# The last pass of a graph kernel split into a gathering half and a scattering half

## The chip, the cores and the metric

One core of one Trainium2 chip. The metric is the device time of one execution in microseconds, the median of several runs.

## The reference, cut

Two layers over 100,000 nodes of 64 channels and 50,000 edges. The change lies in the second: a polynomial of degree 5 of a sparse matrix, whose six weights come out of a small network, and the layer norm behind it.

```python
x = _layernorm(x + _L0_gnn_ref(x, W, b, edge_index))     # edge layer, max over each target
# second layer
norm = deg_inv_sqrt[row] * deg_inv_sqrt[col]
result = coeffs[0] * x
tx = x
for k in range(1, 6):
    tx = segment_sum(norm[:, None] * tx[col], row, num_segments=N)
    result = result + coeffs[k] * tx
x = _layernorm(x + result)
```

## The kernel before

Edges stand in order of their target, in groups of 256 positions, four groups to a round. Horner's rule makes the polynomial: each of four gathering passes (H5, H4, H3, H2, nine rounds each) gathers two rows of 128 positions per group through GpSimd, mixes and weighs them on VectorE, turns them on TensorE, sums along the edges of a target with a scan on VectorE, turns them back and stores them. Beside that, ScalarE makes the dense result in each pass: the nodes without edges, loaded, scaled and stored in chunks of 20 columns (125 x 20 rows). The last pass gathers and sums for 25 rounds and, in the same loop, makes the layer norm of each position and scatters it to the output; then it goes through the other 24 rounds, which have no sums, with scatters alone. GpSimd issues all gathers and scatters in the order of the loop. A slot's next gather waits for its weighed rows, a scatter for the finished result. A barrier of all engines stands between the passes.

Of the kernel before, what the change touches and what calls it, by code (L numbers as in the profile page):

```python
# [34 lines left out]
P = 128  # L35
# [31 lines left out]
KD = 20  # L67
# [58 lines left out]
def build(nc, x, src, dst, W0, b0, W1, b1, W2, b2, out):  # L126
# [17 lines left out]
    with ExitStack() as keep:  # L144
# [11 lines left out]
        with nc.sbuf_tensor("cont", [C, NPOS], U8) as cont, ExitStack() as scope:  # L156
            def sb(name, shape, dt=FP32):
                return scope.enter_context(nc.sbuf_tensor(name, shape, dt))

            k.cont = cont  # L160
            k.to, k.nd = sb("to", [P, NT], U32), sb("nd_rec", [P, NT, 4])
            k.Ds, k.ends, k.M2u = sb("Ds", [P, NT]), sb("ends", [P, NT]), sb("M2u", [P, NT])
            k.mean2, k.M2n = sb("mean2", [NP, NC]), sb("M2n", [NP, NC])
            with nc.psum_tensor("sums", [KN, BANK], FP32) as k.sums_ps:
                edge_pass(nc, d, k)
                mixing(nc, d, k)
            sum_pass(nc, d, k, "H5", 5, gather=d.own, chunks=(0, 8))
            sum_pass(nc, d, k, "H4", 4, gather=d.tab[0], store=d.tab[1][:, 0:C], chunks=(8, 16))
            sum_pass(nc, d, k, "H3", 3, gather=d.tab[1], store=d.tab[0][:, 0:C], chunks=(16, 28))
            sum_pass(nc, d, k, "H2", 2, gather=d.tab[0], store=d.tab[1][:, 0:C], chunks=(28, NCH))  # L170
            last_pass(nc, d, k)
# [1289 lines left out]
def sum_pass(nc, d, k, name, coef, gather, chunks, store=None):  # L1461
# [5 lines left out]

    NS = 4
    first = coef == 5
    width = gather.shape[1]  # L1470
    with ExitStack() as scope:
# [17 lines left out]
        back = sb("back", [P, NS, HT, C])  # L1489
# [4 lines left out]
        node_in, node_made, node_away = slots("node_in", "node_made", "node_away")  # L1494
        blank = sem(f"blank_{name}")
        stores = [t[:, C:2 * C] for t in d.tab] if first else [store]
# [3 lines left out]
        def rounds(eng):  # L1500
            return eng.value_load(k.rounds[0:1, 0:1], min_val=2, max_val=ROUNDS)

        def rounds_more(eng):
            return eng.value_load(k.rounds[0:1, 1:2], min_val=1, max_val=ROUNDS - 1)
# [42 lines left out]
        def _(dve):  # L1547
            more = rounds_more(dve)
            dve.memset(sums[:, NS - 1, HPOS - 1:HPOS], 0.0).then_inc(blank, 1)
# [21 lines left out]

            def running_sum(i, s):
# [17 lines left out]
            if first:  # L1590
# [26 lines left out]
        def _(sp):  # L1617
            def load(i, s):
                before, = settle(sp, k, i)
                sp.wait_ge(back_ready[s], before)  # L1620
                sp.dma_start(own[:, s], position_rows(d.tab[0][:, C:2 * C], i, s)).then_inc(own_in[s], 16)
# [8 lines left out]
            if first:  # L1630
# [3 lines left out]
            landed, = settle(sp, k, n * leaves)  # L1634
            for s in range(NS):
                sp.wait_ge(away[s], landed)


def last_pass(nc, d, k):

# [4 lines left out]
    with ExitStack() as scope:  # L1645
# [3 lines left out]
        def ps(nm, shape):  # L1649
            return [scope.enter_context(nc.psum_tensor(f"{nm}{s}_L", shape, FP32)) for s in range(NS)]  # L1650

# [5 lines left out]
        at, to = sb("at", [P, NS, HT], U32), sb("to", [P, NS, HT], U32)  # L1657
        rows = sb("rows", [P, NS, HT, 3 * C])
        both_own = sb("own", [P, NS, HT, 2 * C])
        own, row = both_own[:, :, :, 0:C], both_own[:, :, :, C:2 * C]  # L1660
        near = sb("near", [P, NS, HT, C])
        weighed = sb("weighed", [P, NS, HT, C])
        Dk = sb("Dk", [P, NT])
        value, z = sb("value", [P, NS, HT, C]), sb("z", [P, NS, HT, C])
        sums = sb("sums", [C, NS, HPOS])
        ahead, y, res = sb("ahead", [P, NS, HT, C]), sb("y", [P, NS, HT, C]), sb("res", [P, NS, HT, C])
# [4 lines left out]
        zT, backT = ps("zT", [C, BANK]), ps("backT", [P, BANK])  # L1671
        at_ready, gathered, value_ready, z_ready, zT_done = slots("at_ready", "gathered", "value_ready", "z_ready", "zT_done")
        scanned, backT_done, own_in, ahead_ready = slots("scanned", "backT_done", "own_in", "ahead_ready")
        near_ready, weighed_ready = slots("near_ready", "weighed_ready")
        y_done, small, M2_done, std_done, shift_done = slots("y_done", "small", "M2_done", "std_done", "shift_done")
# [8 lines left out]
        def rounds_more(eng):  # L1684
            return eng.value_load(k.rounds[0:1, 3:4], min_val=1, max_val=ROUNDS - 1)

# [4 lines left out]
        def _(sp):  # L1691
            def load(i, s):
                before, = settle(sp, k, i)
                sp.wait_ge(y_done[s], before)
                sp.dma_start(both_own[:, s], position_rows(d.own, i, s)).then_inc(own_in[s], 16)

            n, end = rounds(sp), rounds_end(sp)
            with sp.Fori(0, n) as i:
                for s in range(NS):
                    load(i, s)  # L1700
            with sp.Fori(n, end) as i:
                for s in range(NS):
                    load(i, s)

        @block.gpsimd
        def _(pool):
            def gather_group(i, s):
                again, before = settle(pool, k, i + 1, i)
                pool.wait_ge(at_ready[s], again)
                pool.wait_ge(z_ready[s], before)  # L1710
                for j in range(HT):
                    pool.indirect_dma_start(  # L1712
                        out=rows[:, s, j, :], out_offset=None, in_=d.tab[1],
                        in_offset=bass.IndirectOffsetOnAxis(ap=at[:, s, j:j + 1], axis=0),
                    ).then_inc(gathered[s], 16)

            def scatter_group(i, s):
                again, = settle(pool, k, i + 1)
                pool.wait_ge(to_ready[s], again)
                pool.wait_ge(res_ready[s], again)  # L1720
                for j in range(HT):
                    pool.indirect_dma_start(  # L1722
                        out=d.out, out_offset=bass.IndirectOffsetOnAxis(ap=to[:, s, j:j + 1], axis=0),
                        in_=res[:, s, j, :], in_offset=None, bounds_check=N - 1, oob_is_err=False,
                    ).then_inc(away[s], 16)

            more, n, end = rounds_more(pool), rounds(pool), rounds_end(pool)
            staggered(pool, more, NS, (0, gather_group), (4, scatter_group))
            with pool.Fori(n, end) as i:
                for s in range(NS):  # L1730
                    scatter_group(i, s)
# [5 lines left out]
        def _(act):  # L1737
# [3 lines left out]

            def near_part(i, s):
                act.wait_ge(gathered[s], i * (HT * 16) + HT * 16)
                act.wait_ge(z_ready[s], i)
                for j in range(HT):
                    last = act.activation(near[:, s, j], rows[:, s, j, 2 * C:3 * C], ACT.Copy,
                                          scale=Dk[:, ds(i * (NS * HT) + (s * HT + j), 1)])
                last.then_inc(near_ready[s], 1)
# [14 lines left out]
            more, n, end = rounds_more(act), rounds(act), rounds_end(act)  # L1763
            act.wait_ge(blank, 3)
            staggered(act, more, NS, (1, near_part), (3, deviation), (4, target), (4, result))
            with act.Fori(n, end) as i:
# [7 lines left out]
        def _(dve):  # L1774
            more, n, end = rounds_more(dve), rounds(dve), rounds_end(dve)
            dve.memset(sums[:, NS - 1, HPOS - 1:HPOS], 0.0).then_inc(blank, 1)
            used = ROUNDS * NS * HT
            dve.memset(Dc[:, used:], 0.0)
            dve.tensor_scalar(Dc[:, 0:used], k.Ds[:, 0:used], k.coef[:, 1:2], None, ALU.mult).then_inc(blank, 1)
            dve.tensor_scalar(Dk[:, 0:used], k.nd[:, 0:used, 0], k.coef[:, 1:2], None, ALU.mult).then_inc(blank, 1)  # L1780
            dve.wait_ge(blank, 3)

            def fetch(i, s):
                dve.wait_ge(gathered[s], i * (HT * 16))
                dve.tensor_copy(at[:, s], k.nd[:, position_tiles(i, s), 1]).then_inc(at_ready[s], 1)

            def mix(i, s):
                dve.wait_ge(gathered[s], i * (HT * 16) + HT * 16)
                dve.wait_ge(z_ready[s], i)
                dve.scalar_tensor_tensor(value[:, s], rows[:, s, :, C:2 * C], k.coef[:, 2:3], rows[:, s, :, 0:C],  # L1790
                                         ALU.mult, ALU.add).then_inc(value_ready[s], 1)

            def weigh(i, s):
                dve.wait_ge(zT_done[s], i)
                dve.wait_ge(value_ready[s], i + 1)
                dve.tensor_tensor(weighed[:, s], value[:, s], bc(k.nd[:, position_tiles(i, s), 3], C), ALU.mult
                                  ).then_inc(weighed_ready[s], 1)

            def add_near(i, s):
                dve.wait_ge(near_ready[s], i + 1)  # L1800
                dve.wait_ge(weighed_ready[s], i + 1)
                dve.tensor_tensor(z[:, s], weighed[:, s], near[:, s], ALU.add).then_inc(z_ready[s], 1)  # L1802

            def running_sum(i, s):
                prev = (s - 1) % NS
# [106 lines left out]
```

## Time and profile before

| | |
|---|---|
| median of three runs | 3808.63 us (3807.66 to 3811.13) |
| profiled execution | 3808.15 us, span 3806.4 us |
| GpSimd (POOL) busy | 2407.0 us, 63% |
| VectorE (DVE) busy | 2722.7 us, 72% |
| ScalarE (ACT) busy | 2052.1 us, 54% |
| TensorE (PE) busy | 2017.5 us, 53% |
| chain that ended last, last pass | scatters L1722 5%, landing of gathers 4%, gathers L1712 1%, issue 8% (all lines) |

The busy shares are of the whole span, and the stage that the diff touches is its last third: the four gathering passes lie between about 2470 and 2960 us, the last pass behind them. A window row gives, for each engine, its busy time in the stretch and how many instructions it ran; on POOL these are the gathers and scatters. PEclk is the granted clock of TensorE as a share of its full 2.4 GHz. In a row by line, "idle before us" is the engine's idle time ahead of these instructions, and what ended most of it; "issue" is a wait for nothing that the profile shows.

### The profile page before, as it was taken

How to read it: one execution, taken by the hardware profiler on the slowest of the kernel's cores; microseconds unless marked ns; L12 is line 12 of the kernel's file. 1: busy time of each engine (PE TensorE's matmuls, PEld its weight loads, DVE VectorE, ACT ScalarE, POOL GpSimd, SP SyncE). 2: the span in 40 equal slices, each digit the busy share in tenths (PEclk: the TensorE clock that was granted, in tenths of full speed). 3: DMA queues.
4: the chain of work that ended last, by engine and by line, in shares of the span. 5: the costliest groups of instructions: out<-in, count | busy, mean ns of one | idle time of the engine just before them, and what ended most of it. 6: DMA issues, size and time to landing. Idle time of an engine off the chain costs nothing. (4 is left out here: it accounts for less than half of the span.)

```text
span 3806.4 us, 67641 instructions
## 1 busy us (share of the span) xinstructions
PE 2017.5 (53%) x9855; PEld 1222.4 (32%) x9855; DVE 2722.7 (72%) x12654; ACT 2052.1 (54%) x5243; POOL 2407.0 (63%) x2499
## 2 busy tenths in 40 slices
PE   6996554777777747777787777433323111111000
PEld 5775443444444424344444444211111000000000
DVE  8999999877788757787777777734445555555654
ACT  6998885555566534555555555355367222222443
POOL 5666663555555547777777777455555566666776
PEclk9999998899999977777768777655555555555555
DMA  3212442555555544555555555486577222222221
GB/s 119 96 22 74 108 106 58 149 162 161 162 165 163 165 136 114 138 150 141 143 145 140 144 147 138 93 204 171 151 191 184 72 64 65 65 63 66 73 73 53
DMA packets 651487, 460.16 MB, mean 121 GB/s; under 512 B 335241, under 2 KB 547408, under 8 KB 651325
## 3 DMA queue, kind: packets, MB, share of 16 engines
q1 hardware_dynamic: 555060, 314.87, 29.7%
q0 software_dynamic: 83200, 91.59, 10.8%
q10 hardware_dynamic: 13190, 53.36, 4.9%
q14 instruction: 32, 0.26, 0.0%
q8 instruction: 5, 0.08, 0.0%
HBM read 264.41 MB, written 197.86 MB: 121 GB/s over the span
## 5 line engine op out<-in xcount | busy, mean ns | idle before, releaser
L938 POOL DMA_INDIRECT rec<-rec_sb,pos x392 | 388.9, 992 | 323.8 <-issue 312.7
L1722 POOL DMA_INDIRECT out_x<-res_L,to_L x392 | 387.9, 990 | 183.7 <-issue 110.4
L1090 POOL DMA_INDIRECT nd_M<-nd,at_M x400 | 384.4, 961 | 145.0 <-issue 124.6
L1095 POOL DMA_INDIRECT pair_M<-x_ext,at_M x400 | 387.0, 967 | 121.9 <-issue 121.9
L856 PE MATMUL gps<-table,hiT 125*128 125x400 bf16 x1568 | 334.5, 362 | 180.1 <-DVE picked L790 179.0
L1536 ACT ACTIVATE node_H<-node_H,mean,M2n 125x64 f32<-125x64 f32 x800 | 269.2, 426 | 213.1 <-DMA node_H<-in_x 122.7
L1515 POOL DMA_INDIRECT rows_H<-tab,at_H x216 | 204.5, 947 | 161.1 <-issue 119.8
L1877 PE MATMUL zT_L<-ident,z_L 128*64 128x128 f32 x200 | 60.6, 407 | 448.8 <-issue 338.5
L767 DVE SCALAR_TENSOR_TENSOR eq<-srcbc,recs,mask 128x128 bf16<-128x128 f32 (+3 forms) x392 | 196.1, 554 | 134.1 <-DMA srcbc<-src_rows 134.0
L874 ACT ACTIVATE dist<-hibc,part 125x512 f32<-125x512 f32 x196 | 130.7, 714 | 253.1 <-DMA srcbc<-src_rows 253.1
L378 POOL DMA_INDIRECT rows_x<-in_x,at_x x196 | 187.3, 956 | 120.4 <-issue 65.8
L856 PEld LDWEIGHTS gps<-table,hiT 125*128 125x128 bf16 x1568 | 156.6, 105 | 331.7 <-DVE picked L790 213.5
L1117 PE MATMUL back_M<-ident,sums_M 128*128 128x128 f32 x784 | 236.1, 395 | 50.3 <-issue 50.3
L538 POOL DMA_INDIRECT rows_y<-in_x,at_y x196 | 186.4, 951 | 118.7 <-ACT edge_x L565 65.9
L1602 PE MATMUL zT_H<-ident,z_H 128*64 128x128 f32 x288 | 87.6, 408 | 313.8 <-issue 191.1
L1712 POOL DMA_INDIRECT rows_L<-tab,at_L x200 | 196.2, 981 | 78.0 <-issue 65.1
L598 PE MATMUL aps<-ohc_f,ohp_f 128*125 128x400 bf16 x784 | 155.5, 342 | 125.0 <-DVE ohp_f L509 125.0
L363 DVE TENSOR_SCALAR ohc<-iota,lo 128x400 bf16<-128x400 f16 x784 | 221.2, 323 | 0.0
L1117 PEld LDWEIGHTS back_M<-ident,sums_M 128*128 128x128 f32 x784 | 173.1, 267 | 138.7 <-issue 137.8
L439 PE MATMUL cps<-ohc,ohp 128*125 128x400 bf16 x784 | 202.6, 340 | 11.7 <-ACT ohd L398 7.1
L1753 ACT ACTIVATE std_L<-M_L,coef 128x2 f32<-128x2 f32 x196 | 58.0, 296 | 273.5 <-DVE M_L L1850 273.5
L1790 DVE SCALAR_TENSOR_TENSOR value_L<-rows_L,coef 128x128 f32<-128x128 f32 x100 | 35.3, 353 | 237.1 <-DMA rows_L<-tab,at_L 237.1
(304 smaller groups left out, 7043.5 us busy)
## 6 DMA issues: line engine op xcount, KB each, us to landing
tab<-given_M SPq DMA_DIRECT2D x98, 384.0 KB
hibc_f<-dst_hi_rows SPq DMA_DIRECT2D x98, 256.0 KB
hibc<-hi_rows SPq DMA_DIRECT2D x98, 256.0 KB, 3.3
srcbc<-src_rows SPq DMA_DIRECT2D x98, 256.0 KB, 4.2
tab<-given_M SPq DMA_DIRECT2D x98, 256.0 KB
own<-given_M SPq DMA_DIRECT2D x98, 256.0 KB
own_L<-own SPq DMA_DIRECT2D x196, 128.0 KB, 2.1
x_ext<-wide SPq DMA_DIRECT2D x100, 231.0 KB
```

The lines of the kernel that those rows point to most:

```text
L363: last = dve.tensor_scalar(ohc[:, u, j, w], k.iota[:], lo[:, w, t], None, ALU.is_equal)
L439: last = pe.matmul(cps[2 if w else j // 2][:, h, 0:NR], rows[:, u, j, h::2], ohc[:, u, j, w], start=False, stop=True, skip_group_check=True)
L767: last = dve.scalar_tensor_tensor(eq[:, j, 0:n], srcbc[:, s, 0:n], recs[:, t, 1], mask[:, GPOS - n:GPOS], ALU.is_equal, ALU.mult, accum_ou ...
L856: last = pe.matmul(gps[j][:, 0:NR], hiT[:, s, h, j * P:(j + 1) * P], table[:, s, w, h], start=h + w == 0, stop=h + w == 2)
L938: pool.indirect_dma_start(out=d.rec, out_offset=bass.IndirectOffsetOnAxis(ap=pos[:, s, j:j + 1], axis=0), in_=rec[:, s, j, :], in_offset=N ...
L1090: pool.indirect_dma_start(out=nd[:, s, j, :], out_offset=None, in_=d.nd, in_offset=bass.IndirectOffsetOnAxis(ap=at[:, s, j, 0:1], axis=0), ...
L1095: pool.indirect_dma_start(out=pair[:, s, j, C:C + EXT], out_offset=None, in_=d.x_ext, in_offset=bass.IndirectOffsetOnAxis(ap=at[:, s, j, 1 ...
L1117: pe.matmul(back[s % 2][:, j, :], sums[:, s, j * P:(j + 1) * P], k.ident[:], start=True, stop=True)
L1515: pool.indirect_dma_start(out=rows[:, s, j, :], out_offset=None, in_=gather, in_offset=bass.IndirectOffsetOnAxis(ap=at[:, s, j:j + 1], axi ...
L1536: last = act.activation(node[:, s, j], node[:, s, j], ACT.Identity, scale=k.M2n[:, col], bias=k.mean2[:, col])
L1712: pool.indirect_dma_start(out=rows[:, s, j, :], out_offset=None, in_=d.tab[1], in_offset=bass.IndirectOffsetOnAxis(ap=at[:, s, j:j + 1], a ...
L1722: pool.indirect_dma_start(out=d.out, out_offset=bass.IndirectOffsetOnAxis(ap=to[:, s, j:j + 1], axis=0), in_=res[:, s, j, :], in_offset=No ...
```

## The change

The last pass becomes two. The new first half, H1, is a fifth call of the gathering pass: 25 rounds, in which VectorE weighs both parts of a gathered row (ScalarE did one of them before), sums them, and writes the sums of all positions, with the weighted row of the position itself, into one SBUF buffer, `ahead`, that stays until the end. The second half, `results`, takes all 49 rounds: it loads the rows, adds what `ahead` holds for the first 25 rounds, makes the layer norm and scatters. The dense result is cut into chunks of 10 columns in place of 20 and spread over five passes: 80, 160, 160, 160 and 240 columns, where it was 160, 160, 240 and 240.

```diff
-KD = 20
+KD = 10
...
+            with nc.sbuf_tensor("ahead", [P, ROUNDS * 4 * HT * C], FP32) as k.ahead:
+                sum_pass(nc, d, k, "H5", 5, gather=d.own, chunks=(0, 8))
+                sum_pass(nc, d, k, "H4", 4, gather=d.tab[0], store=d.tab[1][:, 0:C], chunks=(8, 24))
+                sum_pass(nc, d, k, "H3", 3, gather=d.tab[1], store=d.tab[0][:, 0:C], chunks=(24, 40))
+                sum_pass(nc, d, k, "H2", 2, gather=d.tab[0], store=d.tab[1][:, 0:C], chunks=(40, 56))
+                sum_pass(nc, d, k, "H1", 1, gather=d.tab[1], chunks=(56, NCH))
+                results(nc, d, k)
...
-            sum_pass(nc, d, k, "H5", 5, gather=d.own, chunks=(0, 8))
-            sum_pass(nc, d, k, "H4", 4, gather=d.tab[0], store=d.tab[1][:, 0:C], chunks=(8, 16))
-            sum_pass(nc, d, k, "H3", 3, gather=d.tab[1], store=d.tab[0][:, 0:C], chunks=(16, 28))
-            sum_pass(nc, d, k, "H2", 2, gather=d.tab[0], store=d.tab[1][:, 0:C], chunks=(28, NCH))
-            last_pass(nc, d, k)
...
+            def weigh_both(i, s):
+                dve.wait_ge(gathered[s], i * (HT * 16) + HT * 16)
+                near = rows[:, s, :, 2 * C:3 * C]
+                dve.tensor_tensor(near, near, bc(Dk[:, position_tiles(i, s)], C), ALU.mult).then_inc(near_ready[s], 1)
+                dve.wait_ge(value_ready[s], i + 1)
+                dve.wait_ge(zT_done[s], i)
+                dve.tensor_tensor(z[:, s], value[:, s], bc(k.nd[:, position_tiles(i, s), 3], C), ALU.mult
+                                  ).then_inc(weighed_ready[s], 1)
+
+            def add_near(i, s):
+                dve.wait_ge(near_ready[s], i + 1)
+                dve.wait_ge(weighed_ready[s], i + 1)
+                dve.tensor_tensor(z[:, s], z[:, s], rows[:, s, :, 2 * C:3 * C], ALU.add).then_inc(z_ready[s], 1)
+
+            def keep_ahead(i, s):
+                dve.wait_ge(backT_done[s], i + 1)
+                dve.wait_ge(own_in[s], i * 16 + 16)
+                dve.scalar_tensor_tensor(k.ahead[:, ds(i * (NS * HT * C) + s * (HT * C), HT * C)],
+                                         own[:, s].rearrange("p j c -> p (j c)"), k.coef[:, 1:2], backT[s][:, 0:HT * C],
+                                         ALU.mult, ALU.add).then_inc(back_ready[s], 1)
...
+            if final:
+                staggered(dve, more, NS, (0, fetch), (2, mix), (4, keep_ahead), (2, weigh_both), (3, running_sum),
+                          (2, add_near))
...
-            staggered(pool, more, NS, (0, gather_group), (4, scatter_group))
-            with pool.Fori(n, end) as i:
+            with pool.Fori(0, end) as i:
...
+            def round_of(i, make_rows):
                 for s in range(NS):
-                    whole_without(i, s)
+                    make_rows(i, s)
                     moments(i, s)
                 for s in range(NS):
                     spread(i, s)
                 for s in range(NS):
                     shifts(i, s)
...
+            with dve.Fori(0, n) as i:
+                round_of(i, whole_with_ahead)
+            with dve.Fori(n, end) as i:
+                round_of(i, whole_without)
```

## Rows read from the trace of the kernel before

**Rows 1.** Windows: busy us (and instructions) by engine, granted clock, DMA share, GB/s.

```profile
2680.00:2700.00 20.00, 8.41 (x32) 3.76 (x32) 12.37 (x39) 0.00 (x0) 15.12 (x17) 0.50 0.33 79
...
2720.00:2740.00 20.00, 6.48 (x24) 2.71 (x24) 9.81 (x33) 14.09 (x42) 11.32 (x12) 0.50 0.75 202
...
3100.00:3200.00 100.00, 18.57 (x71) 8.27 (x72) 56.22 (x298) 27.96 (x102) 68.61 (x70) 0.50 0.23 64
...
3600.00:3700.00 100.00, 0.00 (x0) 0.00 (x0) 58.57 (x434) 44.15 (x157) 76.25 (x79) 0.50 0.25 75
```

**Rows 2.** Groups by line, last pass, 3100 to 3500 us.

```profile
L1796 DVE TENSOR_TENSOR weighed_L<-value_L,nd_rec 128x128 f32<-128x128 f32 x69 | 20.1, 291 | 0.1
...
L1802 DVE TENSOR_TENSOR z_L<-weighed_L,near_L 128x128 f32<-128x128 f32 x69 | 19.6, 284 | 0.0
```

**Rows 3.** Groups by line, gathering passes, 2400 to 2960 us.

```profile
L1536 ACT ACTIVATE node_H<-node_H,mean,M2n 125x64 f32<-125x64 f32 x800 | 269.2, 426 | 213.1 <-DMA node_H<-in_x 122.7 <-issue 84.8 <-ACT node_H L1536 5.6
```

More of the change, by code:

```diff
@@ L1468, in sum_pass @@
     NS = 4
-    first = coef == 5
+    first, final = coef == 5, coef == 1
     width = gather.shape[1]
@@ L1488, in sum_pass @@
         sums = sb("sums", [C, NS, HPOS])
-        back = sb("back", [P, NS, HT, C])
+        if final:
+            Dk = sb("Dk", [P, ROUNDS * NS * HT])
+        else:
+            back = sb("back", [P, NS, HT, C])
         node = sb("node", [NP, NS, KD, C])
@@ L1494, in sum_pass @@
         node_in, node_made, node_away = slots("node_in", "node_made", "node_away")
+        near_ready, weighed_ready = slots("near_ready", "weighed_ready")
         blank = sem(f"blank_{name}")
-        stores = [t[:, C:2 * C] for t in d.tab] if first else [store]
+        stores = [t[:, C:2 * C] for t in d.tab] if first else [] if final else [store]
+        own_sums = d.own[:, 0:C] if final else d.tab[0][:, C:2 * C]
         leaves = 16 * len(stores)
@@ L1500, in rounds @@
         def rounds(eng):
-            return eng.value_load(k.rounds[0:1, 0:1], min_val=2, max_val=ROUNDS)
+            column = 2 if final else 0
+            return eng.value_load(k.rounds[0:1, column:column + 1], min_val=2, max_val=ROUNDS)
         def rounds_more(eng):
-            return eng.value_load(k.rounds[0:1, 1:2], min_val=1, max_val=ROUNDS - 1)
+            column = 3 if final else 1
+            return eng.value_load(k.rounds[0:1, column:column + 1], min_val=1, max_val=ROUNDS - 1)
         @block.gpsimd
@@ L1548, in _ @@
             more = rounds_more(dve)
+            if final:
+                dve.tensor_scalar(Dk[:], k.nd[:, 0:ROUNDS * NS * HT, 0], k.coef[:, 1:2], None, ALU.mult)
             dve.memset(sums[:, NS - 1, HPOS - 1:HPOS], 0.0).then_inc(blank, 1)
@@ L1588, in give_back @@
                     dve.tensor_copy(to, of).then_inc(back_ready[s], 1)
-            if first:
+            if final:
+                staggered(dve, more, NS, (0, fetch), (2, mix), (4, keep_ahead), (2, weigh_both), (3, running_sum),
+                          (2, add_near))
+            elif first:
                 staggered(dve, more, NS, (0, fetch), (2, weigh), (4, give_back), (3, running_sum))
@@ L1620, in load @@
                 sp.wait_ge(back_ready[s], before)
-                sp.dma_start(own[:, s], position_rows(d.tab[0][:, C:2 * C], i, s)).then_inc(own_in[s], 16)
+                sp.dma_start(own[:, s], position_rows(own_sums, i, s)).then_inc(own_in[s], 16)
             def give(i, s):
@@ L1629, in _ @@
             n, more = rounds(sp), rounds_more(sp)
-            if first:
+            if final:
+                staggered(sp, more, NS, (0, load))
+            elif first:
                 staggered(sp, more, NS, (0, load), (3, give))
@@ L1633, in _, with results @@
                 staggered(sp, more, NS, (0, give))
[L1634 to L1639, printed above, removed]
+            if stores:
+                landed, = settle(sp, k, n * leaves)
+                for s in range(NS):
+                    sp.wait_ge(away[s], landed)
+def results(nc, d, k):
     NS = 4
@@ L1647, in sb @@
             return scope.enter_context(nc.sbuf_tensor(f"{nm}_L", shape, dt))
-        def ps(nm, shape):
-            return [scope.enter_context(nc.psum_tensor(f"{nm}{s}_L", shape, FP32)) for s in range(NS)]
         sem = scope.enter_context(semaphores(nc))
@@ L1655, in slots @@
             return [[sem(f"{nm}{s}_L") for s in range(NS)] for nm in names]
-        at, to = sb("at", [P, NS, HT], U32), sb("to", [P, NS, HT], U32)
-        rows = sb("rows", [P, NS, HT, 3 * C])
+        to = sb("to", [P, NS, HT], U32)
         both_own = sb("own", [P, NS, HT, 2 * C])
         own, row = both_own[:, :, :, 0:C], both_own[:, :, :, C:2 * C]
[L1661 to L1666, printed above, removed]
+        y, res = sb("y", [P, NS, HT, C]), sb("res", [P, NS, HT, C])
         st = sb("st", [P, NS, HT, 6])
@@ L1670, in last_pass @@
         Dc = sb("Dc", [P, NT])
[L1671 to L1675, printed above, removed]
+        own_in, y_done, small, M2_done, std_done, shift_done = slots(
+            "own_in", "y_done", "small", "M2_done", "std_done", "shift_done")
         to_ready, res_ready, away = slots("to_ready", "res_ready", "away")
@@ L1682, in rounds @@
             return eng.value_load(k.rounds[0:1, 2:3], min_val=2, max_val=ROUNDS)
-        def rounds_more(eng):
-            return eng.value_load(k.rounds[0:1, 3:4], min_val=1, max_val=ROUNDS - 1)
         def rounds_end(eng):
@@ L1691, in _ @@
         def _(sp):
[L1692 to L1698, printed above, removed]
+            with sp.Fori(0, rounds_end(sp)) as i:
                 for s in range(NS):
[L1700 to L1703, printed above, removed]
+                    before, = settle(sp, k, i)
+                    sp.wait_ge(y_done[s], before)
+                    sp.dma_start(both_own[:, s], position_rows(d.own, i, s)).then_inc(own_in[s], 16)
@@ L1705, in _ @@
         @block.gpsimd
         def _(pool):
[L1707 to L1725, printed above, removed]
@@ L1727, in _ @@
-            more, n, end = rounds_more(pool), rounds(pool), rounds_end(pool)
-            staggered(pool, more, NS, (0, gather_group), (4, scatter_group))
-            with pool.Fori(n, end) as i:
-                for s in range(NS):
-                    scatter_group(i, s)
+            end = rounds_end(pool)
+            with pool.Fori(0, end) as i:
+                for s in range(NS):
+                    again, = settle(pool, k, i + 1)
+                    pool.wait_ge(to_ready[s], again)
+                    pool.wait_ge(res_ready[s], again)
+                    for j in range(HT):
+                        pool.indirect_dma_start(
+                            out=d.out, out_offset=bass.IndirectOffsetOnAxis(ap=to[:, s, j:j + 1], axis=0),
+                            in_=res[:, s, j, :], in_offset=None, bounds_check=N - 1, oob_is_err=False,
+                        ).then_inc(away[s], 16)
@@ L1740, in target @@
                 act.activation(to[:, s], k.to[:, position_tiles(i, s)], ACT.Copy).then_inc(to_ready[s], 1)
[L1742 to L1748, printed above, removed]
             def deviation(i, s):
@@ L1761, in result @@
                 last.then_inc(res_ready[s], 1)
[L1763 to L1766, printed above, removed]
+            with act.Fori(0, rounds_end(act)) as i:
                 for s in range(NS):
@@ L1774, in _ @@
         def _(dve):
-            more, n, end = rounds_more(dve), rounds(dve), rounds_end(dve)
-            dve.memset(sums[:, NS - 1, HPOS - 1:HPOS], 0.0).then_inc(blank, 1)
+            n, end = rounds(dve), rounds_end(dve)
             used = ROUNDS * NS * HT
-            dve.memset(Dc[:, used:], 0.0)
+            dve.memset(Dc[:, used:], 0.0).then_inc(blank, 1)
             dve.tensor_scalar(Dc[:, 0:used], k.Ds[:, 0:used], k.coef[:, 1:2], None, ALU.mult).then_inc(blank, 1)
-            dve.tensor_scalar(Dk[:, 0:used], k.nd[:, 0:used, 0], k.coef[:, 1:2], None, ALU.mult).then_inc(blank, 1)
@@ L1781, in _ @@
[L1781 to L1802, printed above, removed]
@@ L1804, in running_sum @@
-            def running_sum(i, s):
-                prev = (s - 1) % NS
-                dve.wait_ge(zT_done[s], i + 1)
-                dve.wait_ge(backT_done[s], i)
-                dve.wait_ge(scanned[prev], i + 1 if s else i)
-                dve.tensor_tensor_scan(sums[:, s], k.cont[:, ds(i * (NS * HPOS) + s * HPOS, HPOS)], zT[s][:, 0:HPOS],
-                                       sums[:, prev, HPOS - 1:HPOS], ALU.mult, ALU.add).then_inc(scanned[s], 1)
-            def add_ahead(i, s):
-                dve.wait_ge(backT_done[s], i + 1)
+            dve.wait_ge(blank, 2)
@@ L1814, in add_ahead, with whole @@
+            def whole(i, s, part, factor):
                 dve.wait_ge(own_in[s], i * 16 + 16)
-                dve.scalar_tensor_tensor(
-                    ahead[:, s], own[:, s], k.coef[:, 1:2], backT[s][:, 0:HT * C].rearrange("p (j c) -> p j c", c=C),
-                    ALU.mult, ALU.add).then_inc(ahead_ready[s], 1)
-            def whole(i, s, of, factor):
                 dve.wait_ge(res_ready[s], i)
                 for j in range(HT):
-                    last = dve.scalar_tensor_tensor(y[:, s, j], of[:, s, j], factor[:, ds(i * (NS * HT) + (s * HT + j), 1)],
+                    last = dve.scalar_tensor_tensor(y[:, s, j], part(j), factor[:, ds(i * (NS * HT) + (s * HT + j), 1)],
@@ L1826, in whole_with_ahead @@
             def whole_with_ahead(i, s):
-                dve.wait_ge(ahead_ready[s], i + 1)
-                whole(i, s, ahead, k.Ds)
+                whole(i, s, lambda j: k.ahead[:, ds(i * (NS * HT * C) + (s * HT + j) * C, C)], k.Ds)
             def whole_without(i, s):
-                dve.wait_ge(own_in[s], i * 16 + 16)
-                whole(i, s, own, Dc)
+                whole(i, s, lambda j: own[:, s, j], Dc)
             def moments(i, s):
@@ L1857, in shifts @@
                                          ).then_inc(shift_done[s], 1)
-            staggered(dve, more, NS, (0, fetch), (1, mix), (3, add_ahead), (1, weigh), (3, whole_with_ahead), (1, add_near),
-                      (3, moments), (2, running_sum), (3, spread), (4, shifts))
-            with dve.Fori(n, end) as i:
+            def round_of(i, make_rows):
                 for s in range(NS):
-                    whole_without(i, s)
+                    make_rows(i, s)
                     moments(i, s)
@@ L1868, in _ @@
                     shifts(i, s)
-        @block.tensor
-        def _(pe):
-            def turn(i, s):
-                again, before = settle(pe, k, i + 1, i)
-                pe.wait_ge(z_ready[s], again)
-                pe.wait_ge(scanned[s], before)
-                for j in range(HT):
-                    last = pe.transpose(zT[s][:, j * P:(j + 1) * P], z[:, s, j, :], k.ident[:])
-                last.then_inc(zT_done[s], 1)
-            def turn_back(i, s):
-                again, before = settle(pe, k, i + 1, i)
-                pe.wait_ge(scanned[s], again)
-                pe.wait_ge(ahead_ready[s], before)
-                for j in range(HT):
-                    last = pe.transpose(backT[s][:, j * C:(j + 1) * C], sums[:, s, j * P:(j + 1) * P],
-                                        k.ident[0:C, 0:C])
-                last.then_inc(backT_done[s], 1)
-            staggered(pe, rounds_more(pe), NS, (0, turn), (1, turn_back))
+            with dve.Fori(0, n) as i:
+                round_of(i, whole_with_ahead)
+            with dve.Fori(n, end) as i:
+                round_of(i, whole_without)
 _INS = ['x', 'src', 'dst', 'L0_gnn_W', 'L0_gnn_b', 'L1_gnn_W1', 'L1_gnn_b1', 'L1_gnn_W2', 'L1_gnn_b2']
```

## The prediction

> The change acts from about 2470 us on, where GpSimd, which issues every gather and scatter, sets the pace. In the last pass before, both kinds run in one loop: 70 issues per 100 us, or 1.43 us each; in the second class, with scatters alone, 79 per 100 us, or 1.27 us each. In the gathering passes it is 17 gathers in 20 us (1.18 us) while ScalarE is idle, but only 12 in 20 us (1.67 us) while the dense result moves its rows, with the DMA engines 75% busy [rows 1]. TensorE stays at 1.2 GHz throughout (granted 0.50) and waits; its clock costs nothing here.
>
> No gather or scatter is saved. The last pass ran from about 2960 to 3806: some 600 us for 25 rounds of both kinds, then 24 rounds of scatters. After, the new gathering half has 200 gathers. VectorE's work in it, about 1.46 us a group as in the other passes plus two 0.29 us operations [rows 1, 2], should stay near 2.1 us and under GpSimd's 2.36 us for two gathers. The half also carries 240 dense columns: ScalarE's 269 us of work and 85 us of issue for 800 columns [rows 3], with the issue doubled by the smaller chunks, and some DMA waiting, make some 160 us, in which 96 gathers land at 1.67 us; the other 104 take 123 us. With a start that is about 290 us. The scatters of these 25 rounds then take 200 x 1.27 = 254 us, plus about 18 us for a barrier, a drain and a fill. So 562 us stand where 600 stood: 38 us less.
>
> Three earlier passes lose 80 dense columns each, which held GpSimd at 12 instead of 17 for some 38 us, or 11 us a pass; smaller chunks cost ScalarE twice the issues, so I count 25 us for the three, and nothing for the pass that keeps its 160. Sum: 63 us less, the second class unchanged.
>
> The strongest way to slower: VectorE, longer per group and in strict order, holds the new half at 3.6 us a group (360 us), while twice the DMA issues make ScalarE end three passes last; that gives about 3835 us.
>
> I predict 3745 us, 3705 to 3790 in 8 of 10 cases; faster 0.86, within 0.2% 0.06, slower 0.08.

## The result and the profile after

The kernel takes 3714.76 us (3711.53 to 3720.63) where the kernel before, timed beside it, takes 3809.6 us: a ratio of 0.9752, with a 95% interval of 0.9741 to 0.9762. The two profiled executions have spans of 3806.4 and 3713.3 us, 93.1 us apart, and the stages below make up 92.8 us of that. A stage is counted from its first gather or scatter to that of the next stage.

| stage | before, us | after, us | saved |
|---|---|---|---|
| H5 | 116.5 | 103.3 | 13.2 |
| H4 | 115.0 | 103.8 | 11.2 |
| H3 | 126.3 | 107.5 | 18.8 |
| H2 | 126.3 | 104.1 | 22.2 |
| 25 rounds with sums | 588.0 | 307.7 (H1) + 255.4 (results) | 24.9 |
| 24 rounds without | 255.2 | 252.7 | 2.5 |

Some 70 per cent of the gain, 65.4 us, lies in the four passes whose code is the same but for the dense chunks. H4 has the same 160 dense columns in both kernels.

The stage bounds after, from the timeline of GpSimd (start, duration, idle time ahead of it and what ended it):

```profile
2582.14 0.94 POOL L1525 DMA_INDIRECT rows_H<-tab,at_H  x1 [11.18 <-DVE at_H L1566]
...
2685.94 0.94 POOL L1525 DMA_INDIRECT rows_H<-tab,at_H  x1 [10.49 <-DVE at_H L1566]
...
2897.51 0.95 POOL L1525 DMA_INDIRECT rows_H<-tab,at_H  x1 [10.99 <-DVE at_H L1566]
...
3205.22 1.00 POOL L1730 DMA_INDIRECT out_x<-res_L,to_L  x1 [20.27 <-ACT res_L L1753]
```

The windows after, with the columns of [rows 1]:

```profile
2520.00:2540.00 20.00, 8.96 (x35) 4.01 (x34) 10.53 (x34) 0.00 (x0) 14.72 (x16) 0.50 0.64 151
2700.00:2720.00 20.00, 7.35 (x28) 3.24 (x28) 10.99 (x36) 12.15 (x36) 14.50 (x16) 0.50 0.76 205
3100.00:3200.00 100.00, 32.75 (x130) 15.24 (x130) 64.55 (x235) 0.00 (x0) 57.07 (x60) 0.50 0.36 84
3300.00:3400.00 100.00, 0.00 (x0) 0.00 (x0) 59.30 (x438) 44.48 (x157) 76.25 (x79) 0.50 0.23 70
3600.00:3700.00 100.00, 0.00 (x0) 0.00 (x0) 53.34 (x396) 42.81 (x151) 76.25 (x79) 0.50 0.21 65
```

With ScalarE at work the gathering passes now run 15 or 16 gathers in 20 us, as many as with ScalarE idle; before it was 12 against 17 in [rows 1], and 12 to 14 in the other stretches in which ScalarE works throughout. The DMA engines are as busy as before, 0.76 against 0.75. The scatters of the results run at 79 per 100 us in both classes, the pace that the second class had before. The row of 3100 to 3200 holds the end of H1. TensorE is granted 0.50 of its full clock throughout, its level of 1.2 GHz, as before.

What ScalarE's dense work costs, groups by line from 2440 to 3060 us:

```profile
L1546 ACT ACTIVATE node_H<-node_H,mean,M2n 125x64 f32<-125x64 f32 x800 | 273.6, 426 | 288.3 <-issue 149.0 <-DMA node_H<-in_x 134.9 <-ACT node_H L1546 4.4
```

The 800 activations are the same; "issue" ahead of them grew from 84.8 us in [rows 3] to 149.0, since each chunk of 10 columns still needs two loads and two stores.

H4 of the two kernels shows what the smaller chunks did. GpSimd's timeline before:

```profile
2601.88 0.94 POOL L1515 DMA_INDIRECT rows_H<-tab,at_H  x1 [0.30 <-issue]
2605.93 0.94 POOL L1515 DMA_INDIRECT rows_H<-tab,at_H  x1 [3.11 <-issue]
...
2612.17 0.94 POOL L1515 DMA_INDIRECT rows_H<-tab,at_H  x1 [0.30 <-issue]
2616.28 0.94 POOL L1515 DMA_INDIRECT rows_H<-tab,at_H  x1 [3.17 <-issue]
...
2622.51 0.94 POOL L1515 DMA_INDIRECT rows_H<-tab,at_H  x1 [0.30 <-issue]
2625.76 0.94 POOL L1515 DMA_INDIRECT rows_H<-tab,at_H  x1 [2.31 <-issue]
```

and after:

```profile
2595.30 0.94 POOL L1525 DMA_INDIRECT rows_H<-tab,at_H  x1 [0.99 <-issue]
...
2606.08 0.94 POOL L1525 DMA_INDIRECT rows_H<-tab,at_H  x1 [1.03 <-issue]
...
2616.78 0.94 POOL L1525 DMA_INDIRECT rows_H<-tab,at_H  x1 [0.98 <-issue]
```

Issues without a wait follow each other after 0.30 us. Before, a spell of 2.3 to 3.2 us comes every 10 us in these rows, about the time of one 20-column chunk on ScalarE; six gathers lie between two spells, fewer than the eight that the four slots hold. After, spells of about 1 us are left, eight gathers apart. Over all of H4 the idle time beyond 0.30 us, in spells of over 0.6 us and without the start of the pass, sums to 14.6 us before and 3.5 us after: 11.1 us, which is the 11.2 us that H4 gained.

What the gathers lack is their landing. VectorE's waits for the gathered rows over H4, before and after (total, times, longest):

```profile
DVE value_H L1559 <- DMA rows_H<-tab,at_H: 47.5, 21, 9.4
...
DVE value_H L1571 <- DMA rows_H<-tab,at_H: 36.8, 25, 5.2
```

In the kernel before, from 2606 to 2610 us, right behind the first of these spells, ScalarE's queue moved 0.79 MB and the gathers' queue 0.07 MB, about one gather of 128 rows.

### The profile page after: what moved, and what is told of

The parts are those of the page before. It is cut to its first block and busy times, and to the rows that moved or that the text cites. A ratio compares the mean times of both kernels' runs of the same rounds, so it can differ in the third digit from the quotient of the medians.

```text
span 3713.3 us, 68756 instructions
## 1 busy us (share of the span) xinstructions
PE 2005.0 (54%) x9855; PEld 1206.5 (32%) x9855; DVE 2745.5 (74%) x12754; ACT 2006.6 (54%) x5043; POOL 2399.0 (65%) x2499
## 5 line engine op out<-in xcount | busy, mean ns | idle before, releaser
L1525 POOL DMA_INDIRECT rows_H<-tab,at_H x416 | 396.7, 954 | 217.2 <-issue 164.2
L1546 ACT ACTIVATE node_H<-node_H,mean,M2n 125x64 f32<-125x64 f32 x800 | 273.6, 426 | 288.3 <-issue 149.0
L1638 PE MATMUL zT_H<-ident,z_H 128*64 128x128 f32 x488 | 147.8, 407 | 451.1 <-issue 338.0
L1119 PE MATMUL back_M<-ident,sums_M 128*128 128x128 f32 x784 | 226.3, 381 | 51.1 <-issue 51.1
L1119 PEld LDWEIGHTS back_M<-ident,sums_M 128*128 128x128 f32 x784 | 164.6, 255 | 137.8 <-issue 137.3
L1638 PEld LDWEIGHTS zT_H<-ident,z_H 128*64 128x64 f32 x488 | 44.3, 138 | 490.6 <-issue 490.3
L792 DVE SCALAR_TENSOR_TENSOR picked<-gps,ohc 128x400 bf16<-128x400 f32 x392 | 200.7, 566 | 0.0
L441 PE MATMUL cps<-ohc,ohd 128*125 128x400 bf16 x784 | 198.1, 335 | 0.0
```

The lines of the kernel that those rows point to most:

```text
L441: last = pe.matmul(cps[2 if w else j // 2][:, h, 0:NR], rows[:, u, j, h::2], ohc[:, u, j, w], start=False, stop=True, skip_group_check=True)
L792: dve.scalar_tensor_tensor(picked[:, j], gps[j][:, 0:NR], 1.0, ohc[:, s, j], ALU.mult, ALU.mult, accum_out=at[:, s, j:j + 1]).then_inc(got ...
L1119: pe.matmul(back[s % 2][:, j, :], sums[:, s, j * P:(j + 1) * P], k.ident[:], start=True, stop=True)
L1525: pool.indirect_dma_start(out=rows[:, s, j, :], out_offset=None, in_=gather, in_offset=bass.IndirectOffsetOnAxis(ap=at[:, s, j:j + 1], axi ...
L1546: last = act.activation(node[:, s, j], node[:, s, j], ACT.Identity, scale=k.M2n[:, col], bias=k.mean2[:, col])
```

## Experiments

Theory A: the store and the next load of a 20-column chunk, 640 KB each, reach the DMA engines at once and hold up the landing of the gathers for longer than four slots can hide. Theory B, the prediction's: gathers lose time by the dense column, whatever the chunk. The ratios are to the kernel before on the same chip.

| kernel | ratio (95%) | H5 | H4 | H3 | H2 | H1 or last pass |
|---|---|---|---|---|---|---|
| before | 1 | 116.5 | 115.0 | 126.3 | 126.3 | 843.1 |
| small chunks alone | 1.0009 (1.0000 to 1.0019) | 104.9 | 104.5 | 138.7 | 141.2 | 846.2 |
| and the split | 0.9925 (0.9908 to 0.9942) | 104.5 | 103.8 | 138.8 | 138.9 | 304.3 + 508.0 |
| and the spread: after | 0.9752 (0.9741 to 0.9762) | 103.3 | 103.8 | 107.5 | 104.1 | 307.7 + 508.1 |
| after, chunks of 20 | 0.9873 (0.9856 to 0.9889) | 108.2 | 115.2 | 114.0 | 116.2 | 318.9 + 508.0 |
| the same in half rows | 0.9833 (0.9817 to 0.9849) | 106.3 | 109.8 | 112.4 | 109.5 | 320.8 + 508.0 |
| chunks of 20, load and store apart | 0.9812 (0.9796 to 0.9828) | 105.4 | 110.7 | 111.7 | 109.4 | 318.4 + 508.5 |
| after, sums kept last | 0.9684 (0.9668 to 0.9700) | 103.0 | 104.2 | 107.1 | 104.4 | 286.3 + 508.4 |

### Small chunks alone

```diff
-KD = 20
+KD = 10
...
-chunks=(0, 8) ... (8, 16) ... (16, 28) ... (28, NCH)
+chunks=(0, 16) ... (16, 32) ... (32, 56) ... (56, NCH)
```

> The kernel before with chunks of 10 columns in place of 20; the passes keep 160, 160, 240 and 240 columns, the last pass is untouched. Theory A (bursts): each 20-column chunk's loads and stores block the gathers' landing for longer than four slots can hide, GpSimd stalls about 3 us per chunk, and halving the chunk removes that. Then H5 and H4 fall from 116 and 115 us to about 104, as after the whole change, but H3 and H2 rise from 126 to about 140 us, since ScalarE at 36 columns in 20 us needs 133 us for 240 columns and now ends last; together 488 in place of 484 us, so 3805 to 3825 us for the kernel. Theory B (columns, as predicted): the gathers lose time by the column whatever the chunk, and smaller chunks only add issues: H5 and H4 stay at 115 us or more, H3 and H2 140 us, 3830 us or more.

Every pass came out as theory A had it: H5 and H4 fell to 105 us, H3 and H2 rose to 139 and 141 us, and the kernel did not change, at 1.0009. In H3 GpSimd's last gather is long done when H2 may begin; its timeline:

```profile
2793.21 0.95 POOL L1515 DMA_INDIRECT rows_H<-tab,at_H  x1 [0.30 <-issue]
2836.97 0.94 POOL L1515 DMA_INDIRECT rows_H<-tab,at_H  x1 [42.81 <-DVE at_H L1554]
```

and the windows of that stretch (columns of [rows 1]):

```profile
2800.00:2820.00 20.00, 0.44 (x2) 0.29 (x2) 0.41 (x2) 10.99 (x34) 0.00 (x0) 0.50 0.44 122
2820.00:2840.00 20.00, 0.00 (x0) 0.00 (x0) 0.37 (x4) 10.64 (x33) 2.42 (x3) 0.50 0.38 110
```

ScalarE is still making dense rows after the gathers are over. Ahead of H4 and H3 GpSimd waits 10 to 11 us; here it is 42.81 us, and 48.43 us ahead of the last pass. So smaller chunks help only where the dense columns of a pass end before its gathers.

### The split alone

```diff
-chunks=(0, 8) ... (8, 24) ... (24, 40) ... (40, 56) ... (56, NCH)
+chunks=(0, 16) ... (16, 32) ... (32, 56) ... (56, 80) ... (80, NCH)
...
+            if turns_of_four:
                 staggered(act, turns_of_four - 1, NS, (0, load), (2, result))
```

> The kernel after with the dense result spread as before: 160, 160, 240, 240 and 0 columns, in chunks of 10; so beside the run with small chunks alone it is the split of the last pass alone. If the new half H1 is paced by VectorE's loop (2.95 us a group, its wait for TensorE's turn back in it), taking away its 240 dense columns leaves it at 295 to 305 us of the 307.7, and the kernel takes about 3780 us, with H3 and H2 at 140 us. If the dense columns slow its gathers, as predicted (96 gathers at 1.67 us), H1 falls to about 255 us and the kernel takes about 3735 us.

H1 without dense columns takes 304.3 us, 3.4 us less than with 240 of them: the dense rows do not pace it. VectorE's loop does, as its waits indicate and the last run below bears out. The waits in the kernel after, from 3040 to 3180 us, where no dense work is left in H1 (total, times, longest):

```profile
POOL rows_H L1525 <- issue: 47.4, 99, 2.2
DVE ahead L1601 <- PE backT_H L1646: 43.9, 47, 1.0
...
DVE value_H L1571 <- DMA rows_H<-tab,at_H: 1.4, 2, 1.0
```

In each of 47 groups VectorE waits 0.93 us (43.9 / 47) for TensorE to turn the sums back, and almost never for a gather. Against the run with small chunks alone the split is worth 0.0084 of the time, 32 us; the spread, against this run, 0.0173 or 66 us.

Where the split's gain comes from no run shows by itself. The likely place is GpSimd's wait for finished results ahead of its scatters, in the 25 mixed rounds before and in the same 25 rounds of the results after:

```profile
POOL out_x L1722 <- ACT res_L L1759: 72.3, 54, 4.4
...
POOL out_x L1730 <- ACT res_L L1753: 20.9, 3, 20.3
```

After, 20.3 us of it are the start of the results; GpSimd then issues scatter behind scatter.

### Chunks of 20 columns

```diff
-KD = 10
+KD = 20
...
-chunks=(0, 8) ... (8, 24) ... (24, 40) ... (40, 56) ... (56, NCH)
+chunks=(0, 4) ... (4, 12) ... (12, 20) ... (20, 28) ... (28, NCH)
```

> The kernel after with chunks of 20 columns, the same 80, 160, 160, 160 and 240 columns by pass (the buffer that is kept has room for 40 rounds, of which 25 are used). Theory A (bursts): the 3 us stalls come back, H4, H3 and H2 take about 115 us each, H5 110, H1 at most 10 us more, and the kernel takes about 3755 us. Theory B (columns): the passes stay near 104 us or gain a little from half the issues, 3700 to 3718 us.

The spells are back in GpSimd's timeline in H4:

```profile
2604.70 0.94 POOL L1527 DMA_INDIRECT rows_H<-tab,at_H  x1 [0.30 <-issue]
2609.25 0.94 POOL L1527 DMA_INDIRECT rows_H<-tab,at_H  x1 [3.60 <-issue]
...
2615.49 0.94 POOL L1527 DMA_INDIRECT rows_H<-tab,at_H  x1 [0.30 <-issue]
2619.88 0.94 POOL L1527 DMA_INDIRECT rows_H<-tab,at_H  x1 [3.45 <-issue]
```

They sum to 14.8 us in H4, and H4 takes 115.2 us as before. Theory B, by which fewer issues should have helped, falls: 46 us of the gain (0.0121 of 3823 us) are lost with the chunk's size changed, and the unused end of the kept buffer cut off. Beside the kernel before, the three passes with 80 columns fewer still gained 8.3, 12.3 and 10.1 us: with chunks of 20 a dense column has about the price that was predicted. A chunk takes ScalarE about 9.5 us here, where two chunks of 10 take 11 to 12 us after the change.

### Chunks of 20 in half rows

```diff
-                node_dma(act, node_in[s], lambda a, b: node[a:b, s], lambda a, b: by_column[0][a:b, columns(i, s), :])
+                for h in range(2):
+                    node_dma(act, node_in[s], lambda a, b: node[a:b, s, h * (KD // 2):(h + 1) * (KD // 2)],
+                             lambda a, b: by_column[0][a:b, half(i, s, h), :])
```

The stores are cut in the same way.

> As the run with chunks of 20, but each load and store of a chunk is cut into two transfers of 10 columns each, so the contiguous run of a row is 2,560 bytes as after the change, while as many bytes are asked for at once as with chunks of 20. If the length of the rows is what blocks the gathers, the passes take about 104 us and the kernel 3715 to 3725 us. If it is the size of the burst, the stalls stay: passes of about 115 us, 3750 to 3765 us, as with whole rows.

Neither. H4 takes 109.8 us, half way between 115.2 and 103.8; the spells sum to 8.9 us. The profile's packets of ScalarE's queue hold 2.1 KB on average here (7.96 MB in 3835 packets from 2600 to 2660 us), as after the change, against 4.1 KB with whole rows before (7.56 MB in 1825). ScalarE, with twice the issues, is slower too: 10.8 us a chunk in place of 9.5. The length of the rows is now that of the kernel after, whose H4 takes 103.8 us, and the pace nearly so; the 6 us that are left then go most likely with what is asked for at once; the 5.4 us that were gained go with the shorter rows or the slower pace, and the run does not tell which.

### Load and store apart

```diff
-            staggered(act, turns_of_four - 1, NS, (0, load), (2, result))
+            staggered(act, turns_of_four - 1, NS, (2, first_half), (0, load), (2, second_half))
```

> As the run with chunks of 20 columns, whole rows, but ScalarE issues the load of a later chunk after half of the 20 activations, 3.4 us apart from the store, in place of right behind the store. Sizes, rows and the number of transfers stay. If it is the burst, a store and a load of 640 KB each at once, that holds up the gathers' landing for longer than four slots hide, the stalls of GpSimd in H4 fall from 15 to under 6 us, H4 to about 105 us, and the kernel to about 0.977 of the kernel before. If it is the length of the rows or the bytes as such, H4 stays at 115 us and the kernel at 0.987.

Also half way: H4 takes 110.7 us, the spells sum to 10.2 us and are shorter and more frequent. But the run did not move the load away. The trace shows its two transfers issued after one to three activations, as ScalarE's queue issues ahead of its arithmetic, 1.14 us behind the store and not 3.4. With the load right behind the store, in the run with chunks of 20 columns, it was 0.83 us. The rows of that run, then those of this one:

```profile
2627.78 0.79 ACTq L124 DMA_DIRECT2D out_x<-node_H  x2
2628.61 1.91 ACTq L124 DMA_DIRECT2D node_H<-in_x  x2
...
2627.02 0.80 ACTq L124 DMA_DIRECT2D out_x<-node_H  x2
2627.87 0.44 ACT L1547 ACTIVATE node_H<-node_H,mean,M2n 125x64 f32<-125x64 f32 x1 [0.88 <-ACT node_H L1547]
2628.16 0.67 ACTq L124 DMA_DIRECT2D node_H<-in_x  x1
```

What changed is ScalarE's pace: its activations no longer wait for the load's issue, and a chunk takes 7.6 us in place of 9.5. So the burst theory is not tested by this run, and why H4 gained 4.5 us is not known.

### Sums kept last

```diff
-                staggered(dve, more, NS, (0, fetch), (2, mix), (4, keep_ahead), (2, weigh_both), (3, running_sum),
-                          (2, add_near))
+                staggered(dve, more, NS, (0, fetch), (2, mix), (2, weigh_both), (3, running_sum), (2, add_near),
+                          (4, keep_ahead))
```

> The kernel after, with one step of VectorE's loop in H1 moved: the write of a group's sums into the kept buffer comes last in the loop, behind the adding of the near rows, in place of third. In the trace after it waits 0.93 us in each group for TensorE to turn the sums back. If that wait in VectorE's order is what holds H1 at 2.95 us a group, a group falls to GpSimd's two issues, about 2.5 us, H1 from 307.7 to about 260 us and the kernel to about 0.964 of the kernel before. If H1 waits for its gathers, as the prediction had it with the dense rows, it stays at 300 to 308 us and the kernel at 0.975.

H1 fell by 21.4 us to 286.3, half of what was expected. Its windows (columns of [rows 1]), with the dense rows and behind them:

```profile
2960.00:2980.00 20.00, 6.35 (x26) 2.91 (x25) 12.85 (x46) 11.24 (x33) 14.06 (x15) 0.50 0.77 200
2980.00:3000.00 20.00, 8.09 (x32) 3.76 (x32) 14.48 (x53) 13.05 (x39) 12.91 (x14) 0.50 0.80 208
...
3080.00:3100.00 20.00, 8.07 (x32) 3.73 (x32) 15.94 (x57) 0.00 (x0) 15.12 (x17) 0.50 0.45 105
3100.00:3120.00 20.00, 8.07 (x32) 3.74 (x32) 15.55 (x56) 0.00 (x0) 15.26 (x16) 0.50 0.45 102
```

Without ScalarE's work H1 now runs at 16 to 17 gathers in 20 us, GpSimd's own pace; with it, mostly at 14 to 15. VectorE's wait for TensorE's turn is gone, and it waits for gathers in its place, from 2910 to 3020 us with the dense rows and from 3060 to 3150 us behind them:

```profile
DVE value_H L1571 <- DMA rows_H<-tab,at_H: 38.2, 22, 6.9
...
DVE value_H L1571 <- DMA rows_H<-tab,at_H: 19.5, 35, 1.8
```

So VectorE's wait is what held H1 in the kernel after, and it hid a loss to the dense rows that shows once it is gone.

## Why the prediction was right, and where its sum was not

The prediction said 3745 us, 3705 to 3790 us, and faster; the kernel takes 3714.76 us, faster by 95 us, inside the range and 30 us below the likeliest time. The sum had 63 us less, 38 from the last pass and 25 from the four gathering passes ahead of it. The four passes gave 40 us more than that and the last pass 13 less, so the total is nearer than its terms.

- **The term that was mis-sized is the one of the earlier passes.** It was said that three passes lose 80 dense columns each, worth 11 us a pass, less something for twice the issues, and that the pass that keeps its 160 columns gains nothing: 25 us. The four passes gained 65.4 us; the pass with the same 160 columns fell from 115.0 to 103.8 us. The price by the column, read from 12 gathers in 20 us, holds while the chunk has 20 columns: with chunks of 20 put back into the changed kernel the three passes still gained 30.7 us, and the fourth nothing (115.2 us). The step that failed is to count the smaller chunk only as a cost. A chunk's store and the next load go out together, and GpSimd then stalls for up to 3 us about every 10, since its next gathers wait for slots whose rows have not landed. With chunks of 10 columns the passes run 15 or 16 gathers in 20 us, where they ran 12 to 14 beside the same DMA load. That is worth 34.9 us in the four passes and 11.2 us in the new gathering half: the kernel takes 0.9873 of the time before with chunks of 20 and 0.9752 with chunks of 10.
- **The main cause of the gain is the smaller chunk together with the spread.** Chunks of 10 columns alone, in the kernel before, changed nothing (1.0009): two passes fell to 105 us, and the two that carried 240 columns rose to 139 and 141 us, because ScalarE, with its cost by the chunk paid twice as often, was still at work when the gathers were over. Split last pass and small chunks with the old spread gave 0.9925; spreading the columns, so that no short pass carries over 160, gave the rest. So on top of small chunks the split is worth 32 us and the spread 66 us. Where the split's gain comes from was not tested by itself; in the traces, GpSimd's waits for finished results (72.3 us in the 25 mixed rounds before) shrink to 20.9 us, nearly all of it at the start.
- **The last pass came out as summed, by luck.** 562 us were forecast for the two halves of the 25 rounds, and they take 563.1 us (307.7 and 255.4). The rounds stood at 588.0 before, not at 600, so 24.9 us were saved there and not 38, with another 2.5 in the rounds without sums. The scatters by themselves run at 1.27 us, as said. For the gathering half, however, it was said that VectorE stays under GpSimd's pace (2.1 us of work a group against 2.36 us for two gathers) and that 240 dense columns slow the gathers. Without any dense column that half takes 304.3 us in place of 307.7. So a loss that was nearly absent and a wait that was left out stood in for each other. VectorE paces the half, at about 2.95 us a group: 2.0 us of work and 0.93 us in which it waits for TensorE to turn the sums back. Moving the write of the sums to the end of VectorE's loop took the wait away and the half fell to 286.3 us, the kernel to 0.9684. The forecast counted the busy time of an engine that works in strict order and left out what it waits for. It also said that TensorE's clock, at 1.2 GHz throughout, costs nothing because TensorE waits; with VectorE waiting for TensorE's turn that no longer follows, and no run has this half at another clock.
- **The way to slower did not come.** It needed 3.6 us a group in the new half, where it is 2.95, and ScalarE ending the passes last. The second does happen, by 32 us or more a pass, but only with 240 columns in chunks of 10 in a short pass.
- **What stays open** is what in a chunk of 20 columns makes the stall. Fetched and stored in two half rows each, such chunks gave 109.8 us in the pass that takes 115.2 with whole rows and 103.8 with chunks of 10. The 6 us left go most likely with the amount asked for at once, since the row length is then that of the kernel after and the pace nearly so; the 5.4 us gained go with the shorter rows or with ScalarE's slower pace (10.8 us a chunk in place of 9.5). A run meant to issue the load 3.4 us behind the store left it 1.14 us behind, where it had been 0.83, and made ScalarE faster (7.6 us a chunk); its 110.7 us in that pass have no explanation. The gathering half takes 11 to 13 us longer with any form of 20-column chunk (318.4 to 320.8 us); there VectorE waits 29.5 to 33.4 us for gathers while dense rows move, against 20.9 us with chunks of 10, so the same stall is the likely cause.

By the traces the stall is one of GpSimd's gathers waiting behind ScalarE's transfers on the DMA engines: in the 4 us behind one spell ScalarE's queue moved 0.79 MB and the gathers' 0.07 MB. In the pass with 160 columns GpSimd's idle time of this kind was 14.6 us before and 3.5 us after. The Trainium skill, DMA: Bandwidth & Descriptors, section Queues, rings and completion order, says that each DMA engine goes round the queues that have work and changes only between packets. By that rule shorter packets let the gathers in sooner, if the profile's packets are those of the rule, which no run shows. The trace agrees in part: halving the packets of ScalarE's queue from 4.1 to 2.1 KB, with as much asked for at once, took the idle time from 14.8 to 8.9 us, but with unchanged rows and a faster ScalarE it was 10.2 us as well.

The same page, section Rules for kernel authors, advises at least 1 MiB per transfer for bandwidth and coalescing small ones. The measurement decides otherwise here: halving a chunk from 640 to 320 KB made the passes with 80 or 160 columns faster, since they end with their gathers and not with the dense rows; with 240 columns in a short pass it made them slower, 126.3 to 139 and 141 us.

## What to carry to other kernels

When a background stream shares the DMA engines with latency-bound gathers, look for idle spells at the period of the stream's chunks before charging the loss to its bytes: 11 us of a 115 us pass went with the chunk's size at equal bytes. Then see to it that the stream, whose cost by the chunk rises as chunks shrink, ends before the work it hides behind; here that took a longer pass to put 240 columns in. And count for an in-order engine its waits with its work: 2.0 us of work were 2.95 us of pace, and moving one instruction to the end of the loop gave 21 us back.

## What was not expected of the hardware

- A share of busy DMA engines of 0.76 goes with 16 gathers in 20 us after the change, and one of 0.75 with 12 before it; with chunks of 20 back in the changed kernel the lower rate came back. The busy share did not tell how long a gather waits.
- ScalarE's queue issued a load that stands behind ten activations in the program after one to three of them, 1.14 us behind the store, where it was 0.83 us with no activation between. Its place in the program did not space the transfers out.
- A wait can hide another: in H1 the dense rows cost 3.4 us while VectorE waited for TensorE; with that wait gone, 14 to 15 gathers in 20 us stand beside the dense rows and 16 to 17 without.
